# A new order of the stages on four engines of an attention and mixture-of-experts kernel

**Profile.** How to read it: one execution, slowest core, us unless ns; L and a number is a source line. 1 busy time by engine, 2 the same in 40 slices (tenths; PEclk the granted TensorE clock), 3 DMA queues, 4 the chain that set the end, 5 groups by cost and what they waited for, 6 DMA issues and landing times.

```text
span 58.4 us, 1252 instructions; the slowest of 8 cores (57.7 to 58.4 us)
## 1 busy us (share of the span) xinstructions
PE 51.9 (89%) x370; PEld 44.2 (76%) x370; DVE 38.8 (66%) x125; ACT 31.6 (54%) x99; POOL 37.6 (64%) x65
## 2 busy tenths in 40 slices
PE   1969999999989999997999999999999999999200
PEld 2727999855743656696899989999999999999100
DVE  0255899969999899999782836392052553395940
ACT  4501151260730889863977998578654564692400
POOL 5899117998999990591006777886949658973000
PEclk9999999999999999999999999999999999999999
DMA  0699998930000000000000000000000000000022
GB/s 0 185 276 175 229 257 265 284 129 0 0 0 0 0 0 17 0 0 0 6 0 0 0 0 11 6 0 0 0 0 0 0 0 11 0 0 0 6 84 90
DMA packets 1158, 2.97 MB, mean 51 GB/s; under 512 B 128, under 2 KB 384, under 8 KB 1152
## 3 DMA queue, kind: packets, MB, share of 16 engines
q1 hardware_dynamic: 1152, 2.89, 17.8%
HBM read 2.63 MB, written 0.26 MB: 50 GB/s over the span
## 4 chain that ended last, share of the span: by engine, by line
PE 59%; DVE 24%; issue 6%; POOL 5%; DVEq 1%; ACT 0%; POOLq 0%
PE state L624 7%; DVE qs L897 5%; PE state L556 4%; PE state L557 4%; PE state L613 4%; PE state L558 4%; PE bank_k L468 4%; PE bank_v L624 3%; DVE ret_sb L911 3%; PE state L489 3%; POOL centre L1057 3%; PE bank_m L624 2%; PE bank_q L556 2%; PE bank_k L556 2%; DVE xm L952 2%
## 5 line engine op out<-in xcount | busy, mean ns | idle before, releaser
L765 ACT ACTIVATE cbc<-state 128x256 f32<-128x256 f32 x16 | 6.2, 385 | 5.6 <-PE state L613 5.6
L790 POOL TENSOR_TENSOR kv<-qk,v 128x512 f32<-128x512 f32 x7 | 7.4, 1078 | 2.6 <-ACT v L662 2.5
L489 PE MATMUL state<-kv,upto_now 128*128 128x512 f32 x16 | 7.7, 593 | 0.0
L1170 POOL TENSOR_TENSOR hid<-part,cbc 128x256 f32<-128x256 f32 x8 | 5.8, 733 | 1.8 <-DVE part L1006 0.8
L1170 POOL TENSOR_TENSOR part<-sil,cbc 128x256 f32<-128x256 f32 x8 | 5.8, 737 | 1.6 <-ACT cbc L765 1.0
L1006 DVE TENSOR_TENSOR hid<-state,part 128x256 f32<-128x256 f32 x8 | 3.2, 421 | 4.8 <-PE state L558 3.1
L624 PE MATMUL state<-w_down,hid 128*128 128x128 f32 x36 | 5.8, 278 | 0.0
L556 PE MATMUL state<-xm_hi,w_up 128*128 128x256 f32 x18 | 5.7, 318 | 0.0
L613 PE MATMUL state<-comb_t,sel 128*128 128x256 f32 x16 | 5.4, 337 | 0.0
L897 DVE TENSOR_TENSOR qs<-state,qk 128x1024 f32<-128x1024 f32 x4 | 4.9, 1214 | 0.6 <-PE state L489 0.6
L557 PE MATMUL state<-xm_hi,w_up 128*128 128x256 f32 x18 | 5.1, 281 | 0.0
(11 more groups left out here) (203 smaller groups left out, 165.3 us busy)
## 6 DMA issues: line engine op xcount, KB each, us to landing
g_in<-in_gates SPq DMA_DIRECT2D x1, 584.0 KB, 8.0
u_in<-in_ups SPq DMA_DIRECT2D x1, 576.0 KB, 9.1
w_down<-in_downs SPq DMA_DIRECT2D x1, 576.0 KB, 10.2
third<-in_third SPq DMA_DIRECT2D x1, 320.0 KB, 5.9
second<-in_second SPq DMA_DIRECT2D x1, 257.0 KB, 3.1
first<-in_first SPq DMA_DIRECT2D x1, 256.0 KB, 3.0
result<-x SPq DMA_DIRECT2D x2, 128.0 KB, 1.9
```

Of the source, the lines that this page charges most:

```text
L489: mm(state[r][:, half(h)], upto_now[:, :], kv[b][r][h][:, :], start=True, stop=True).then_inc(sems["pre_ps"], 1)
L765: activate(cbc[j][:, :], bank_c[:, 0:N], Copy).then_inc(sems["cbc_done"], 1)
L790: return engine.tensor_tensor(kv[b][r][h][:, :].rearrange("p (h v u) -> p h v u", v=DH, u=DH), k.unsqueeze(2).broadcast_to([P, HH, DH, DH] ...
L1170: tt(dst[:, :], other[:, :], cbc[n - 1][:, :], ALU.mult).then_inc(weight_used(b, n)[0], 1)
```

**Timings so far.**

| | before |
|---|---|
| median of 3 runs | 60.27 us (60.19 to 61.52) |
| profiled execution | 60.41 us |
| its span, slowest core | 58.4 us (cores 57.7 to 58.4) |
| TensorE busy | 51.9 us, 89% |
| VectorE busy | 38.8 us, 66% |
| ScalarE busy | 31.6 us, 54% |
| GpSimd busy | 37.6 us, 64% |
| chain that ended last | TensorE 59%, VectorE 24%, issue 6%, GpSimd 5% |

**Task.**

```python
x = x + layernorm(attn(layernorm(x), WQ, WK, WV, WO, gamma, beta))   # x: 16 x 256 x 128
x = x + layernorm(ffn(layernorm(x), router_w, router_bias, up, gate, down, shared...))

def attn(x):                       # 16 heads of 8
    Q, K = xpos_rotate(x @ WQ), xpos_rotate(x @ WK)
    QKD = (Q K^T) * decay_mask     # causal, per head
    R = group_norm(QKD @ (x @ WV), gamma, beta)
    return R @ WO

def ffn(x):
    scores, idx = top_k(x @ router_w.T + router_bias, 2)
    combine = scatter(softmax(scores), idx)
    out = sum over experts e of combine[e] * (silu(x @ gate[e]) * (x @ up[e])) @ down[e]
    return out + (silu(x @ sh_gate.T) * (x @ sh_up.T)) @ sh_down.T
```

**Patch.** The four lists are written in another order. Every stage is called as often as before with the same arguments, and its waits and instructions are the same. In the first stage, TensorE's two early `warm.0` and its `warm_columns.0` go behind `centre_wq` and `project_v.0`, `sum_kv` goes ahead of `project.1.0`, `project.1.1` ahead of all prefix sums, and `turn_q` ahead of two of block 0's. VectorE does `rotate.0.1` ahead of `outer_dve.0.0.1`, `rotate.1.1` ahead of `apply.0.0`, and `make_sel` behind `hidden.0.0`. The order of the units, of the products of `down` and of the last norms changes too. ScalarE's list is cut to its beginning and end here.

```diff
@@ -75,53 +75,54 @@
 
 STAGES = dict(
     pe="""
-        warm.0 warm.0 warm_rows.0 warm_columns.0 centre_wk centre_wv project.0.0 centre_wq project_v.0 project.0.1
-        project_v.1 project.1.0 sum_kv prefix.0.0.0 prefix.0.0.1 project.1.1 prefix.0.1.0 centre_wo prefix.0.1.1
-        warm.2 warm.2 warm.2 warm.2 turn_q prefix.1.0.0 prefix.1.0.1 prefix.1.1.0 turn_ret.0.0 inter project_out.0.0 prefix.1.1.1 turn_ret.0.1
-        warm.1 warm.1 project_out.0.1 warm_rows.1 warm_columns.1 warm_rows.1 warm_columns.1 warm.1 warm.1 warm.1 warm.1 warm.1 warm.1 warm.1 turn_xm.0.0 turn_xm.0.1
-        warm.1 warm.1 warm.1 route.0 turn_ret.1.0 gate.0.0 turn_ret.1.1 up.0.0 up.0.1 gate.0.1 gate.0.2
-        project_out.1.0 project_out.1.1 up.0.2 gate.0.3 up.0.3 turn_comb.0 gate.0.4 gate.0.5 up.0.4 down.0.0.0
-        spread.0.0 up.0.5 gate.0.6 turn_xm.1.0 spread.0.1 down.0.0.1 turn_xm.1.1 gate.0.7 spread.0.2 gate.0.8 up.0.6
-        spread.0.3 route.1 down.0.1.1 spread.0.4 down.0.1.0 up.0.7 down.0.2.0 spread.0.5 down.0.2.1 down.0.3.0
-        gate.1.0 down.0.3.1 spread.0.6 gate.1.1 down.0.4.1 down.0.4.0 down.0.5.0 spread.0.7 turn_comb.1 up.0.8 up.1.0
-        spread.1.0 gate.1.2 gate.1.3 down.0.5.1 down.0.6.0 up.1.1 spread.1.1 down.0.6.1 down.0.7.1 down.0.7.0
-        down.0.8.0 spread.1.2 up.1.2 down.1.0.0 down.0.8.1 spread.1.3 gate.1.4 gate.1.5 up.1.3 spread.1.4 gate.1.6
-        down.1.0.1 down.1.1.0 spread.1.5 up.1.4 gate.1.7 gate.1.8 spread.1.6 down.1.2.0 down.1.3.0 down.1.1.1 up.1.5
-        up.1.6 spread.1.7 down.1.4.0 down.1.2.1 up.1.7 down.1.5.0 up.1.8 down.1.6.0 down.1.3.1 down.1.4.1 down.1.5.1
-        down.1.7.0 down.1.8.0 down.1.6.1 down.1.7.1 down.1.8.1
+        warm_rows.0 centre_wk centre_wv project.0.0 centre_wq warm.0 project_v.0 warm.0 warm_columns.0 project.0.1
+        project_v.1 sum_kv project.1.0 project.1.1 prefix.0.0.0 prefix.0.0.1 turn_q prefix.0.1.0 centre_wo
+        prefix.0.1.1 inter warm.2 warm.2 prefix.1.0.0 warm.2 prefix.1.0.1 prefix.1.1.0 turn_ret.0.0 prefix.1.1.1
+        project_out.0.0 warm.2 turn_ret.0.1 project_out.0.1 warm.1 warm_rows.1 warm.1 warm.1 warm_rows.1 warm.1 warm.1
+        warm.1 warm.1 warm_columns.1 warm.1 warm.1 warm.1 warm.1 warm.1 warm_columns.1 turn_xm.0.0 turn_xm.0.1 route.0
+        gate.0.0 turn_ret.1.0 turn_ret.1.1 up.0.0 gate.0.1 up.0.1 gate.0.2 project_out.1.0 project_out.1.1 gate.0.3
+        up.0.2 turn_comb.0 gate.0.4 up.0.3 up.0.4 spread.0.0 down.0.0.0 gate.0.5 gate.0.6 spread.0.1 up.0.5
+        turn_xm.1.0 gate.0.7 spread.0.2 gate.0.8 turn_xm.1.1 down.0.0.1 down.0.1.1 up.0.6 spread.0.3 down.0.1.0 up.0.7
+        route.1 spread.0.4 gate.1.0 down.0.2.0 down.0.2.1 spread.0.5 gate.1.1 down.0.3.0 up.0.8 down.0.4.0 spread.0.6
+        gate.1.2 up.1.0 turn_comb.1 gate.1.3 spread.0.7 down.0.5.0 gate.1.4 down.0.6.0 spread.1.0 up.1.1 down.0.3.1
+        down.0.4.1 spread.1.1 down.0.7.0 up.1.2 down.0.5.1 spread.1.2 down.0.6.1 gate.1.5 gate.1.6 spread.1.3
+        down.0.8.0 down.0.7.1 up.1.3 spread.1.4 down.0.8.1 up.1.4 down.1.0.1 spread.1.5 down.1.1.1 gate.1.7 down.1.0.0
+        down.1.1.0 spread.1.6 up.1.5 down.1.2.0 down.1.2.1 down.1.3.0 gate.1.8 spread.1.7 up.1.6 down.1.4.0 up.1.7
+        down.1.5.0 up.1.8 down.1.6.0 down.1.3.1 down.1.4.1 down.1.7.0 down.1.8.0 down.1.5.1 down.1.6.1 down.1.7.1
+        down.1.8.1
     """,
     act="""
-        sqrt_table.0 take_w.0 take_w.1 take_v.0.0 take_v.0.1 take_v_ps take_k up_high.0 take_v.1.0 take_wo take_v.1.1
-        gate_high.0 head_square.0.0 head_root.0.0 head_square.0.1 take_qt take_ret.0.0 head_root.0.1 take_inter
-        var_y.0.0 y_root.0.0 take_ret.0.1 gate_high.1 var_y.0.1 y_root.0.1 up_high.1 var_x1.0.0 ln2_root.0.0
...
-        silu.1.6 take_c.1.5 take_c.1.6 silu.1.7 silu.1.8 take_c.1.7 sqrt_table.1 y2_root.1.0 y2_root.1.1
+        take_w.0 take_w.1 take_v.0.0 take_v.0.1 take_v_ps take_k sqrt_table.0 up_high.0 take_qt take_v.1.0 take_wo
+        head_square.0.0 up_high.1 take_v.1.1 head_root.0.0 gate_high.0 head_square.0.1 gate_high.1 take_inter
+        head_root.0.1 take_ret.0.0 var_y.0.0 take_ret.0.1 y_root.0.0 var_y.0.1 y_root.0.1 var_x1.0.0 var_x1.0.1
...
+        take_c.1.5 silu.1.6 silu.1.7 take_c.1.6 silu.1.8 take_c.1.7 sqrt_table.1 y2_root.1.0 y2_root.1.1
     """,
     dve="""
-        make_sel x_stats.0 wv_head_sums x_aggr.0 table_dve.0.0 x_spread.0 centre_wv_heads rotate.0.0 x_recip.0
-        rotate_sum.0.0 x_shift.0 x_stats.1 table_dve.0.1 x_eps.0 x_aggr.1 outer_dve.0.0.1 rotate.0.1 x_recip.1
-        rotate_sum.0.1 mask_kv x_eps.1 x_shift.1 apply.0.0 rotate.1.1 reduce.0.0 rotate_sum.1.1 head_var.0.0 apply.0.1
-        head_recip.0.0 reduce.0.1 scale_heads.0.0 head_var.0.1 apply.1.0 head_recip.0.1 scale_heads.0.1 reduce.1.0
-        y_recip.0.0 apply.1.1 y_recip.0.1 first_residual.0.0 first_residual.0.1 reduce.1.1 ln2_recip.0.0 ln2_recip.0.1
-        norm_x1.0.0 norm_x1.0.1 head_var.1.0 head_var.1.1 xm_high_dve.0.0 xm_high_dve.0.1 xm_low.0.0 xm_low.0.1
-        head_recip.1.0 head_recip.1.1 scale_heads.1.0 scale_heads.1.1 logits.0 best.0 best_index.0 score_gap.0
-        hidden.0.0 one_hot.0 hidden.0.1 hidden.0.2 first_residual.1.0 hidden.0.3 first_residual.1.1 norm_x1.1.0
-        norm_x1.1.1 hidden.0.4 hidden.0.5 xm_low.1.0 xm_low.1.1 logits.1 best.1 score_gap.1 best_index.1 hidden.0.6
-        hidden.0.7 one_hot.1 hidden.1.0 hidden.0.8 hidden.1.1 hidden.1.2 y2_stats.0.0 hidden.1.3 y2_aggr.0.0
-        y2_stats.0.1 y2_aggr.0.1 hidden.1.4 hidden.1.5 hidden.1.6 y2_centre.0.0 y2_centre.0.1 second_residual.0.0
-        hidden.1.7 hidden.1.8 y2_stats.1.0 y2_aggr.1.0 second_residual.0.1 y2_stats.1.1 y2_recip.1.0 y2_aggr.1.1
-        y2_centre.1.0 y2_centre.1.1 y2_recip.1.1 second_residual.1.0 second_residual.1.1
+        x_stats.0 wv_head_sums x_aggr.0 centre_wv_heads table_dve.0.0 x_spread.0 rotate.0.0 x_recip.0 table_dve.0.1
+        rotate_sum.0.0 rotate.0.1 x_eps.0 rotate_sum.0.1 outer_dve.0.0.1 x_stats.1 rotate.1.1 x_aggr.1 rotate_sum.1.1
+        mask_kv apply.0.0 x_recip.1 reduce.0.0 apply.0.1 head_var.0.0 reduce.0.1 head_recip.0.0 x_eps.1
+        scale_heads.0.0 head_var.0.1 apply.1.0 head_recip.0.1 x_shift.0 scale_heads.0.1 reduce.1.0 y_recip.0.0
+        apply.1.1 y_recip.0.1 first_residual.0.0 first_residual.0.1 reduce.1.1 ln2_recip.0.0 ln2_recip.0.1 norm_x1.0.0
+        norm_x1.0.1 head_var.1.0 head_var.1.1 xm_high_dve.0.0 xm_high_dve.0.1 xm_low.0.0 xm_low.0.1 head_recip.1.0
+        head_recip.1.1 scale_heads.1.0 scale_heads.1.1 logits.0 best.0 score_gap.0 best_index.0 x_shift.1 one_hot.0
+        hidden.0.0 make_sel hidden.0.1 hidden.0.2 first_residual.1.0 hidden.0.3 first_residual.1.1 norm_x1.1.0
+        norm_x1.1.1 hidden.0.4 hidden.0.5 xm_low.1.0 xm_low.1.1 hidden.0.6 hidden.0.7 logits.1 best.1 score_gap.1
+        best_index.1 one_hot.1 hidden.1.0 hidden.0.8 hidden.1.1 hidden.1.2 hidden.1.3 y2_stats.0.0 y2_aggr.0.0
+        y2_centre.0.0 hidden.1.4 second_residual.0.0 y2_stats.0.1 hidden.1.5 y2_aggr.0.1 y2_centre.0.1 hidden.1.6
+        hidden.1.7 hidden.1.8 second_residual.0.1 y2_stats.1.0 y2_aggr.1.0 y2_centre.1.0 y2_stats.1.1 y2_recip.1.0
+        y2_aggr.1.1 second_residual.1.0 y2_centre.1.1 y2_recip.1.1 second_residual.1.1
     """,
     pool="""
-        tables make_heads make_ident make_centre pads table_pool.1.0 table_pool.1.1 make_upto outer_pool.0.0.0
-        x_spread_pool.1 outer_pool.0.1.0 outer_pool.0.1.1 rotate_pool rotate_pool_sum outer_pool.1.0.0
-        outer_pool.1.0.1 outer_pool.1.1.0 outer_pool.1.1.1 gate_low.0 up_low.0 up_low.1 gate_low.1 hot_weights.0
+        tables make_ident pads make_centre table_pool.1.0 table_pool.1.1 make_heads make_upto outer_pool.0.0.0
+        outer_pool.0.1.0 outer_pool.0.1.1 x_spread_pool.1 rotate_pool rotate_pool_sum outer_pool.1.0.0
+        outer_pool.1.0.1 outer_pool.1.1.0 outer_pool.1.1.1 gate_low.0 up_low.0 gate_low.1 up_low.1 hot_weights.0
         combine.0 combine_low.0 y_rstd.1.0 y_rstd.1.1 ln2_rstd.1.0 ln2_rstd.1.1 weigh.0.1 weigh.0.2 weigh.0.3
-        weigh.0.4 weigh.0.5 hot_weights.1 combine.1 combine_low.1 weigh.0.6 weigh.0.7 weigh.0.8 weigh.1.1 weigh.1.2
+        weigh.0.4 hot_weights.1 combine.1 combine_low.1 weigh.0.5 weigh.0.6 weigh.0.7 weigh.1.1 weigh.0.8 weigh.1.2
         weigh.1.3 weigh.1.4 weigh.1.5 y2_rstd.0.0 weigh.1.6 weigh.1.7 weigh.1.8 y2_rstd.0.1
     """,
 )
```

More of the change, by code:

```diff
@@ L95 @@
-        gate_high.0 head_square.0.0 head_root.0.0 head_square.0.1 take_qt take_ret.0.0 head_root.0.1 take_inter
-        var_y.0.0 y_root.0.0 take_ret.0.1 gate_high.1 var_y.0.1 y_root.0.1 up_high.1 var_x1.0.0 ln2_root.0.0
-        var_x1.0.1 head_square.1.0 ln2_root.0.1 head_square.1.1 head_root.1.0 head_root.1.1 silu_table silu.0.0
-        take_ret.1.0 tanh.0 take_ret.1.1 softmax.0 silu.0.1 var_y.1.0 silu.0.2 var_y.1.1 silu.0.3 take_comb.0
-        var_x1.1.0 var_x1.1.1 silu.0.4 silu.0.5 take_c.0.0 silu.0.6 take_c.0.1 xm_high.1.0 xm_high.1.1 take_c.0.2
@@ L100 @@
```

(15 more changed lines are left out.)

**Outcome.** The edit cost 5.1% of the run time.

The kernel got slower: 63.77 us (median of 4 runs, 63.09 to 64.12) against 60.23 us (60.07 to 61.52), a ratio of 1.0513 with a 95% interval of 1.0432 to 1.0594, which is about 3.1 us. The ratio comes from undisturbed runs alone, 63.09 and 63.44 us for the changed kernel.

What follows compares the result with a forecast made beforehand. The prediction took VectorE to bound the kernel up to 28 us and TensorE after that. Its terms, 60.27 - 0.7 + 1.3 - 0.2, gave 60.7 us, taken as 60.4 because fillers may fall partly into waits; range 59.0 to 61.8 us.

Steps and rivals of the forecast that it cites:

- The first stage is bound by VectorE, and the question is when it hands over to TensorE.: Whole kernel: VectorE bounds it up to 28 us, TensorE after that; what matters is the hand-over time and the tail.
- VectorE's stretch from the first `apply` to the hand-over gets 0.7 us shorter: VectorE, apply.0.0 to hand-over: second block's queries (1.17 us) turned earlier, where 0.55 us were spent waiting; 0.7 us less.
- tiny instructions of about 0.15 us: VectorE: three or four such instructions move the other way from the queries' rotation, within the net 0.7 us gain.
- The early fillers and the later query projection make the first `apply` 1.3 us late: TensorE's first stage: fillers between centre_wq and project.0.1 put apply.0.0 at 14.2 us instead of 12.92, 1.3 later.
- the fillers may fall partly into waits: TensorE's early fillers: the reason given for taking 60.4 us instead of the summed 60.7.
- `make_sel`'s 1.2 us behind the first `hidden` should be covered: VectorE, behind hidden.0.0: make_sel's 1.2 us should be covered; no term in the sum.
- The expert stage may win or lose 0.3 us by its new order: TensorE stage after the hand-over: the new order may win or lose some 0.3 us; no term in the sum.
- The tail gets 0.2 us shorter: Kernel's end: second_residual.1.0 no longer behind both centrings, first sequence's last product ends sooner; 0.2 us less.

**Why the prediction was wrong.**

The change made the kernel 5.1% slower (63.77 us against 60.23), and the forecast was 60.4 us with a range up to 61.8. **The main cause is the fillers**: TensorE's products of zeros, which the change put in front of products that VectorE waits for. With the early and the late group back where they stood, and every other reordering kept, the kernel took 60.14 us, 0.7% less than the kernel before on the same chip (ratio 0.9931, 0.9884 to 0.9978). With these two groups alone moved, the kernel before became 2.4% slower (ratio 1.0237, 1.0178 to 1.0297). Four more fillers between the prefix sums, which the change also spreads out, were never moved by themselves. Point by point:

1. *The first stage is bound by VectorE, and the question is when it hands over to TensorE.* Right as far as it went. But the hand-over is itself a product of TensorE, the transpose of `xm`, and the forecast took it as VectorE's time alone.
2. *VectorE's stretch from the first `apply` to the hand-over gets 0.7 us shorter, because the second block's queries are turned ahead of it.* Right in kind, a little over in size: up to `xm` it went from 12.68 to 12.18 us on the mean of the cores, 0.5 us. Of the "tiny instructions of about 0.15 us" that move the other way one was not tiny: `shift` (2 numbers per partition) took 0.77 us at 21.40 us, beside a GpSimd subtraction that ran from 20.55 to 22.15, where the kernel before did it in 0.15 us ahead of the first `apply`.
3. *The early fillers and the later query projection make the first `apply` 1.3 us late.* Right: 1.18 us late on the mean core (12.58 to 13.76 us), 1.65 on the slowest ones. The fillers carry it, not the order of the projections: with them alone put back, it started at 12.42 us and the kernel took 61.76 us instead of 63.77. The forecast then softened this term ("the fillers may fall partly into waits"). In the new order they did not: VectorE waited 1.03 to 2.18 us for the query projection behind them, where it had not waited at all.
4. *The step that failed: the late fillers are no term of the sum at all; the forecast put them at nothing without a reason.* The diff moves three filler products from behind the transpose of `xm` to in front of it, and two more from in front of the output projection to behind it. The forecast mentions only the early ones. The late ones run 1.6 us past the moment when both `xm` are ready (27.36 to 28.99 us on the slowest core); the transpose came 2.22 us after the start of `xm` instead of 1.18, and VectorE stood idle for 1.60 us. With this group alone put back the transpose came after 0.62 us and the kernel took 61.87 us. The other half of the same omission: `xm` had become quicker (0.60 us for the two instead of 1.23), and the fillers hid it.
5. *`make_sel`'s 1.2 us behind the first `hidden` should be covered.* On VectorE they were. On GpSimd they were not: `hot_p`, on the way to the router's weights, took 1.03 us beside it instead of 0.29, and TensorE waited 0.70 us. With `make_sel` back in front the stretch from the router to the last `down` was 26.58 us instead of 27.30. With the fillers back, the new place of `make_sel` costs 0.5 us from the first `apply` to the end (42.97 us against 42.50 on the mean core). The whole times do not separate it (ratio 0.9931 with the fillers alone back, 0.9869 with `make_sel` back too, intervals overlapping).
6. *The expert stage may win or lose 0.3 us by its new order.* It lost 0.3: with `make_sel` out of the way it took 26.58 us against 26.29 before.
7. *The tail gets 0.2 us shorter.* 0.12 us (1.73 to 1.61).

Put together on the mean core: +1.18 - 0.50 + 1.04 - 0.05 + 1.01 - 0.12 = +2.56 us (2.57 unrounded). The forecast's terms for points 2, 3 and 7 sum to +0.4 against a measured +0.56; the missing 2 us are points 4 to 6. The rest of the 3.1 us measured is the cores drifting apart at the first `apply` (12.30 to 12.93 us before, 13.12 to 14.58 after), as the slowest core sets the time. They drift apart with TensorE's early products, which take nearly twice as long at first and become short at a different moment on each core: the query projection behind the fillers took 0.71 us on the core that was first at its first `apply` and 1.22 us on the one that was last.

That TensorE goes on with zeros while a finished operand waits follows from the queue being worked off in order, which the trace shows (the transpose is issued right behind the last filler, at 28.99 us, with its operand done at 27.36). The Trainium skill, page "PSUM — Partial Sum Buffer", section "Engine vs sequencer instructions", says the same: matmuls start and complete in program order. The trace agrees: the transpose started only when the last filler had.

**What to carry to other kernels.**

Filler products are work like any other to an in-order engine: one that stands in front of a product which another engine waits for delays it by what it still runs once the operand is ready (1.05 us for the late group in the old order, 1.60 in the new one, where the operand came sooner). One behind that product costs nothing as long as TensorE would be idle there: with three fillers between the transpose and the router's product that stretch took 1.25 us, without them 1.30. When a diff reorders, look for each filler, and each cheap setup instruction, at what now stands right behind it and when that operand is ready; an unchanged count says nothing. A hand-over between engines has two sides, so check the receiving queue's position too before you price a gain on the giving side.

**What the runs showed that was not expected.**

- **VectorE and GpSimd hold each other up when both read SBUF.** GpSimd's `hot_p` took 1.03 us when it started beside `make_sel`, in the four kernels with `make_sel` there, and 0.29 us in the four without. In the other direction a VectorE product of 2 numbers per partition (`ln_e<-ln_v,eps_t`) started at 8.71 us in the kernel before and took 1.03 us, up to where GpSimd's outer product (8.58 us, 1.14 us long) ended. The Trainium skill, page "SBUF — State Buffer", section "Who interferes with whom", says that a VectorE instruction with two SBUF inputs contends with a GpSimd instruction that reads SBUF, and that issue order decides which of the two blocks. Both observations agree; each of these VectorE instructions has two inputs in SBUF. The quicker `xm` may be of the same kind, though it has one input there: before, its pair took 1.23 us beside a GpSimd subtraction (25.21 us, 1.29 us long), and after, with GpSimd done, 0.60 us. That was not tested by itself.
- **TensorE's products are slow early on, and for how long differs from core to core.** Two filler instructions of 128 columns took 0.63 us at 6.42 us and 0.39 us at 23.63 us in the changed kernel, and four instructions of a projection took 1.06 us at 6.90 us and 0.61 at 12.72 in the kernel before. So a filler of the same size costs more early than late. The eight column fillers took 0.66 us at 8.27 us on the core with the latest first `apply` and 0.43 us at 7.62 us on the one with the earliest. On a core with a granted clock of 0.50, in the changed kernel with only `make_sel` put back in front, they also took 0.66 us. The granted clock in these early windows reads 1.00, so the rows do not say why the products are slow there.
- **A clock drop in the middle of the kernel.** With `make_sel` in front and the fillers in their changed places, one core in each of four executions had a mean clock of 0.942. In the profiled one TensorE was at 1.2 GHz for about 6.8 us around the hand-over there, where the late fillers then took twice as long and turned 1.93 us from `xm` to its transpose into 4.67. With the early fillers back instead, two cores of one execution in five showed it. It is not bound to these orders: the kernel before had two cores at a mean clock of 0.91 in one execution of 62.5 us, and with both groups of fillers and `make_sel` back four cores stood at 0.81 to 0.85 in one of 69.3 us. TensorE had been busy for 1.71 of the 2 us before it, and 1.45 of 2 us on a neighbouring core that kept its clock, so idle time just before does not tell the two apart. What brings it about stays open.
